# Edge-list graph kernel: the order of TensorE at the seam between x sums and products, skipped zero fills, and one-hots ahead over units

## The diff under test

Five things are changed. The fills of steps 16 and 17 and of steps 1 to 15 stand in conditions of their own; the rows of steps 18 to 24 are filled only if n_s is over 18, otherwise the semaphore is raised at once. POOL's rounds stand twice in its program: for n_s up to 18 they gather from a view of the first 18,432 part rows (and the zero row), else from all. VectorE's one-hots run four groups ahead over the border between units. TensorE takes chunk 26 behind x unit 25, chunk 27 behind x unit 26, and the two turns behind unit 27; ScalarE's `edge_cols` 0 and 1 follow the last `x_out`. TensorE's `dst_before(nhi, 4)` moves behind group 0.

```diff
-SLOTS = 18
+SLOTS, FEW_STEPS = 18, 16
+FEW_ROWS = 3 * (SLOTS * 2 * CG * P + 1)
...
-EDGE_UNITS = 14
+EDGE_ALONE = 25
...
-            for i in range(CIT):
-                with e.If(n_fill <= i):
-                    for g in (i * 2, i * 2 + 1):
-                        e.dma_start(trows[g], ZERO[:, 0:3 * D].unsqueeze(1).to_broadcast([P, CG, 3 * D])).then_inc(s["zfill"], 16)
+            def fill_steps(lo, hi):
+                for i in range(lo, hi):
+                    with e.If(n_fill <= i):
+                        for g in (i * 2, i * 2 + 1):
+                            e.dma_start(trows[g], ZERO[:, 0:3 * D].unsqueeze(1).to_broadcast([P, CG, 3 * D])).then_inc(s["zfill"], 16)
+
+            fill_steps(FEW_STEPS, SLOTS)
+            with e.If(n_fill < FEW_STEPS):
+                fill_steps(1, FEW_STEPS)
+            with e.If(n_fill > SLOTS):
+                fill_steps(SLOTS, CIT)
+            with e.If(n_fill < SLOTS + 1):
+                e.sem_inc(s["zfill"], 32 * (CIT - SLOTS))
...
-            def round_(k, count):
+            def round_(k, count, rows):
...
-                        g.indirect_dma_start(G[:, n % GS, 0:D], None, TB3, bass.IndirectOffsetOnAxis(ap=take[k][:, n:n + 1], axis=0),
+                        g.indirect_dma_start(G[:, n % GS, 0:D], None, rows, bass.IndirectOffsetOnAxis(ap=take[k][:, n:n + 1], axis=0),
...
-            round_(1, n_s2)
-            update_rows(1)
-            round_(2, n_s2)
-            update_rows(2)
-            round_(3, n_e)
+            def rounds(rows):
+                round_(1, n_s2, rows)
+                update_rows(1)
+                round_(2, n_s2, rows)
+                update_rows(2)
+                round_(3, n_e, rows)
+                e.sem_inc(s["pool_tick"], 1)
+
+            with e.If(n_s < SLOTS + 1):
+                rounds(TB3[0:FEW_ROWS, :])
+            with e.If(n_s > SLOTS):
+                rounds(TB3)
...
             for u in range(UNITS):
                 if u + 1 < UNITS:
                     row_ones(u + 1)
-                else:
-                    edge_cols(0)
-                    edge_cols(1)
...
+            edge_cols(0)
+            edge_cols(1)
             n_s = seg_steps(e)
...
-                    for g in range(lo, hi + LAG):
-                        if g < hi:
+                    for g in range(lo + LAG if u else lo, hi + LAG):
+                        if g < CT // 2:
                             build_ones(k, g)
...
-                elif u <= FLAG_UNIT + EDGE_UNITS:
-                    for c in share(UNITS, EDGE_UNITS, u - FLAG_UNIT - 1):
+                elif u < UNITS - 1:
+                    lo = 2 * (u - FLAG_UNIT - 1)
+                    for c in range(lo, lo + 2) if u < EDGE_ALONE else (u + 1,):
                         edge_chunk(c)
                         list_chunk(c)
-                elif u == UNITS - 2:
+                else:
                     edge_turn(0)
                     edge_turn(1)
...
-            dst_before(nhi[:, :], 4)
...
             def list_work(g):
                 v_ = g - LOOK_AT_G
-                if g == 1:
+                if g == 0:
+                    dst_before(nhi[:, :], 4)
+                elif g == 1:
                     first_ranks(5)
```

## The computation

```python
def _edge_conv(x, src, dst, edge_attr, W, b, denom):
    msg = jnp.concatenate([x[src], edge_attr], axis=1) @ W + b
    s = jax.ops.segment_sum(msg, dst, num_segments=x.shape[0])
    return s / denom[:, None]
...
h = _edge_conv(x, src, dst, edge_attr, W0, b0, denom)
outputs = [h]
for W, b in ((W1, b1), (W2, b2), (W3, b3)):
    cat = jnp.concatenate(outputs, axis=1)
    z = _edge_conv(cat, src, dst, edge_attr, W, b, denom)
    outputs.append(z)
return outputs[-1]          # x = layernorm(x + this)
```

## The kernel as it stood

| | us |
|---|---|
| median of the runs (3, from 1001.44 to 1001.55) | 1001.54 |
| profiled execution, its own time | 1003.43 |
| its span, first to last instruction | 1001.6 |
| POOL busy | 703.4 (70%) |
| VectorE (DVE) busy | 685.1 (68%) |
| ScalarE (ACT) busy | 513.0 (51%) |
| TensorE (PE) busy, matmuls | 461.7 (46%) |

### Its profile

The page is one execution under the profiler, slowest core; times in us unless marked ns, Lnnn a source line. Parts: engine busy times, 40 slices in busy tenths (PEclk is TensorE's granted clock), DMA queues, the critical chain, the costliest instruction groups (busy, mean ns, idle before and its releaser), DMA issues.

```text
span 1001.6 us, 13461 instructions
## 1 busy us (share of the span) xinstructions
PE 461.7 (46%) x2876; PEld 344.1 (34%) x2876; DVE 685.1 (68%) x2422; ACT 513.0 (51%) x1350; POOL 703.4 (70%) x652
## 2 busy tenths in 40 slices
PE   2456655777757889977925200540045561000000
PEld 1346553554534556644514200430045551000000
DVE  6888898877866987676566667848669973798000
ACT  7667774756546667665614066425565540276100
POOL 6677776777752777777757387738777873777775
PEclk9555565656557999999858555755557875555555
DMA  6899993999994577655577299948999981654111
GB/s 176 232 292 273 292 305 88 314 327 315 294 371 158 198 245 239 222 193 202 200 227 242 52 269 312 335 125 213 298 344 327 320 274 50 199 162 144 53 50 38
DMA packets 224327, 224.65 MB, mean 224 GB/s; under 512 B 18994, under 2 KB 206251, under 8 KB 224207
## 3 DMA queue, kind: packets, MB, share of 16 engines
q1 hardware_dynamic: 193551, 153.22, 49.1%
q0 software_dynamic: 26336, 44.55, 16.5%
q10 hardware_dynamic: 4320, 25.56, 6.2%
HBM read 116.84 MB, written 132.35 MB: 249 GB/s over the span
## 4 chain that ended last, share of the span: by engine, by line
POOL 16%; DVE 12%; DMA 10%; issue 8%; PE 5%; ACT 2%; DVEq 0%; POOLq 0%; SPq 0%
POOL out_rows L739 6%; POOL part_rows L713 4%; POOL G L700 4%; DVE AC L1642 3%; DMA area<-x_and_z_of_nodes 3%; PE segp L2109 2%; POOL EC L732 2%; DMA G<-part_rows,dsti 2%; DMA G<-part_rows,previ 1%; DMA G<-part_rows,s0r 1%; DVE area L1657 1%; DMA EC<-x_and_z_of_nodes,idx 1%; ACT area L880 1%; DMA out_rows<-area 1%; PE hp L2109 1%
## 5 line engine op out<-in xcount | busy, mean ns | idle before, releaser
L666 POOL DMA_INDIRECT G<-x_in,srci x196 | 210.1, 1072 | 78.5 <-issue 54.5
L676 POOL DMA_INDIRECT x_and_z_of_nodes<-area,sum_rows x140 | 141.4, 1010 | 66.7 <-ACT area L852 36.9
L880 ACT ACTIVATE area<-area,AC 128x128 f32<-128x128 f32 x299 | 117.5, 480 | 43.1 <-DVE AC L1664 43.1
L700 POOL DMA_INDIRECT G<-part_rows,s0r x70 | 78.2, 1118 | 23.6 <-issue 18.6
L818 ACT ACTIVATE UT<-segp,UT 128x1 f32 x168 | 43.9, 261 | 96.5 <-PE segp L1868 72.3
L852 ACT ACTIVATE area<-hp,zero,inv 128x512 f32<-128x512 f32 x72 | 53.3, 775 | 63.5 <-DMA x_and_z_of_nodes<-area,sum_rows 28.7
L2103 PE MATMUL segp<-ZERO 128*128 128x390 f16 (+1 forms) x34 | 14.2, 419 | 150.8 <-DVE EC L1684 143.1
L732 POOL DMA_INDIRECT EC<-x_and_z_of_nodes,idx x58 | 61.8, 1066 | 31.2 <-issue 16.2
L1868 PE MATMUL segp<-SX,G 128*128 128x128 f32 x336 | 80.1, 428 | 3.3 <-ACT SX L794 3.3
L1868 PEld LDWEIGHTS segp<-SX,G 128*128 128x128 f32 x336 | 73.0, 326 | 3.5 <-ACT SX L794 3.5
L873 ACT ACTIVATE AC<-AC,eps 128x13 f32<-128x13 f32 x30 | 9.2, 306 | 126.4 <-DVE AC L1650 122.7
(11 more groups left out here) (471 smaller groups left out, 1527.3 us busy)
## 6 DMA issues: line engine op xcount, KB each, us to landing
part_rows<-area SPq DMA_DIRECT2D x36, 768.0 KB, 4.3
area<-x_and_z_of_nodes SPq DMA_DIRECT2D x30, 832.0 KB, 7.8
x_and_z_of_nodes<-ZERO SPq DMA_DIRECT2D x24, 1024.0 KB
x_and_z_of_nodes<-x_in SPq DMA_DIRECT2D x24, 1024.0 KB
area<-x_in SPq DMA_DIRECT2D x23, 832.0 KB, 8.0
out_rows<-area ACTq DMA_DIRECT2D x23, 832.0 KB, 5.6
part_rows<-ZERO SPq DMA_DIRECT2D x14, 768.0 KB, 10.6
LATE<-x_in SPq DMA_DIRECT2D x7, 832.0 KB, 7.4
```

Of the source, the lines that this page charges most:

```text
L666: g.indirect_dma_start(G[:, slot, 0:D], None, x, bass.IndirectOffsetOnAxis(ap=srci[:, c:c + 1].bitcast(u32), axis=0), bounds_check=last_no ...
L676: g.indirect_dma_start(XZ2, bass.IndirectOffsetOnAxis(ap=sum_rows[:, c:c + 1], axis=0), HS3[:, q % 2, j, 3 * D:4 * D], None, bounds_check= ...
L700: g.indirect_dma_start(G[:, n % GS, 0:D], None, TB3, bass.IndirectOffsetOnAxis(ap=take[k][:, n:n + 1], axis=0), bounds_check=last_part, oo ...
L880: last = a.activation(XLS[b][:, k], XLS[b][:, k], ACT.Identity, bias=shift[:, b, r:r + 1], scale=rs[:, b, r:r + 1])
```

## On the chip

Change in run time: -1.3%.

The changed kernel takes 988.43 us (median of four runs, 984.5 to 991.7) against 1001.49 us before; the ratio is 0.987, its 95% interval 0.985 to 0.990. The forecast was 990.3 us, in a range from 985.5 to 997. It is 13.1 us faster where 11.2 were forecast. The profiled execution took 988.91 us around a span of 987.1.

What follows compares the result with a forecast made beforehand. The product stage was taken as paced by POOL's 140 scatters. An 8.0 us earlier group 5 plus 3.3 in the rounds minus 0.1 gave 11.2 us, so 1001.54 became 990.3 us, range 985.5 to 997.

Steps and rivals of the forecast that it cites:

- Part 1: Skipping 14 fills of unused steps makes VectorE's two register loads of chunk 24 normal: 5.45 us of VectorE, bounds 0 to 5.45.
- Rival A: Loads of chunk 24 stay slow without the fills; 2.8 us gained there, 6.0 with the rounds, 995.5 us; chance 0.14.
- Part 2: Last x units among last chunks: x unit 26 before chunk 27 eats 2.2 of 5.45 us; VectorE's tail moves 3.25 us.
- Part 3: First list step behind group 0: POOL starts 10.2 us earlier, waits 2.3 at group 5, scattered 8.0 us earlier.
- rival D: TensorE's clock low in the product stage: gain used up from 29 us at 1.2 GHz, 1007.9 us at 45; chance 0.06.
- Part 4: One-hots ahead over unit borders in the rounds: ends wait for rows, 1.1 us a round, 3.3 us, bounds 0 to 5.1.
- Rival C: The rounds give nothing, as rows are last or extra one-hots delay the sums: 993.6 us; chance 0.10.
- Part 5: POOL's gathers from fewer rows, rounds held twice in its program: same descriptors, cost 0.1 us, bounds 0 and 3.46.

Runs made afterwards that it cites:

- run with fills out of DRAM: Kernel before, with its 14 fills of steps 18 to 24 read from rows of x in DRAM instead of SBUF's zero tile: 996.62 us, ratio 0.996.
- run with zero matmuls: Changed kernel plus 40 f16 matmuls on zeros in TensorE's wait for the first mark at group 4: 988.61 us.
- two runs with zero matmuls: Changed kernel with 40 zero matmuls at group 4, 988.61 us; with 30 of them and VectorE's list step sooner, 986.05 us.
- Part 4 alone: Kernel before with only the one-hots running ahead over unit borders: 998.72 us, ratio 0.997.
- Part 1 undone: Changed kernel with the 14 fills issued as before: 994.42 us, ratio to the kernel before 0.992.
- Part 1 alone: Kernel before with the fills of steps 18 to 24 skipped and rounds, written once, gathering from the first 18,432 part rows: 995.76 us, ratio 0.992.
- Part 2 undone: Changed kernel with chunks 26 and 27 ahead of x unit 26, turns ahead of x unit 27, ScalarE's copies ahead of last x sums: 990.47 us, ratio 0.987.

## Review

### Why the prediction was right

**Part 1: right in mechanism and size.** Both loads of chunk 24 became normal, and the fills slowed no other load of the two lines (the first load of c0r, 1.287 us in the kernel before, is as slow without fills). 5.45 us were forecast; the part alone gives 6.0 and its removal costs 6.0. Rival A is refuted by every profile without fills. The run with fills out of DRAM adds what the forecast could only suspect: the source in SBUF is what slows the loads. The Trainium skill's sentence (Trainium Architecture — The Big Picture, "What this means for kernel authors") that lanes and DMA ports "can't contend with each other" does not cover an engine's register load from SBUF: 0.956 us grew to 3.746 beside the burst, and with the source moved to DRAM it was 0.953.

**Part 2: the term was mis-sized.** The forecast let x unit 26 eat 2.2 of the 5.45 us and put chunk 27's sum at 296.3 us. It came at 293.79. The forecast hung that sum on the start of chunk 27 on TensorE. It hangs on VectorE's own row: VectorE takes 3.9 us from chunk to chunk and makes this sum straight behind the one before it, and TensorE had 1.30 us of waiting to give ahead of chunk 27 anyway. x unit 26 ran at 2.4 GHz besides, 1.58 us for 12 matmuls instead of 2.91, but that was not needed. In the run with zero matmuls, whose edit comes only later, it ran at 1.2 GHz in the same place, and chunk 27 began 5.53 us behind chunk 26 on TensorE instead of 3.94:

```profile
287.10 0.61 PE L1900 MATMUL lp<-ZERO 128*128 128x512 f16 x1
...
289.51 2.91 PE L1884 MATMUL segp<-SX,G 128*128 128x128 f32 x12
...
292.63 0.57 PE L1900 MATMUL lp<-ZERO 128*128 128x512 f16 x1
```

```profile
293.88 0.32 DVE L1313 TENSOR_TENSOR EC<-EC,lp 128x160 f32 x1 [0.31 <-DVE AC L1336]
```

Chunk 27's sum came 11.8 us after the load of chunk 24, against 11.7 in the changed kernel. x unit 27 was the second thing put too late: it began at 294.25 us and reached its last column at 297.32, 3.96 us after that column's gather at 293.36, where the rows were expected at 299.1 to 301.4. A landing of 5.4 us, taken from round 1, was too long for the gathers of x.

**Part 3: right in kind, 1.7 us too small, and its wait in another place.** The first scatter was forecast at 307.3 and came at 304.95; list_firsts at 310.5, and it came at 308.00. That is the 2.5 us of Part 2. From list_firsts to group 5 it took 25.67 us where 24.9 were forecast, so group 5 came at 333.67 instead of 335.4. The wait of POOL was to be one of 2.3 us at group 5. It was three, 2.7 us together, one group earlier, because the marks are pieces of group 4 on TensorE. The forecast followed VectorE's row only to edge_split(3) and not to the marks that stand between group 4's blocks. It missed the clock too: behind the wait for the first mark TensorE was at 1.2 GHz for the next two blocks. In the two runs with zero matmuls, where the clock held, the way from first mark to group 5 was 1.0 to 1.4 us shorter. This is rival D on a small scale: between first and last scatter TensorE spent 17.1 us at 1.2 GHz instead of 13.7, 3.4 us more, far from the 29 us from which it would have turned the sign.

**Part 4: right in mechanism, its size uncertain.** Near the ends of the rounds TensorE waits for rows, as forecast, and no longer for one-hots. In the means of the profiles the ends became 1.6, 2.6 and 1.3 us shorter, where 1.1 each were forecast. Some of that was given back within the rounds: in the first profile after the change round 3's gathers, first to last, took 100.8 us instead of 98.3. The stretch of the rounds is 4.4 us shorter, against 3.3. Rival C is not borne out by the stretch, though the total of Part 4 alone does not exclude it.

**Part 5: nothing, as forecast.** 988.52 with one copy, 988.43 and 989.05 with two.

**The sum.** Forecast 8.0 + 3.3 - 0.1 = 11.2. In the profiles round 1 starts 9.1 us earlier, the rounds take 5.0 us less and the last stage 0.4 less, 14.5 in the span; the medians differ by 13.1. Both main terms were too small, by 1.1 and 1.7 us, with the same sign; part of the 5.0 us of the rounds is the chance of one profile, since the means give 4.4. That 11.2 came so near to 13.1 is sound for Part 1. For the rest it is in part luck: the wait of POOL (2.3 us forecast, 2.7 measured) came near its size in another place and for another reason than the forecast gave. The prices are not separate, either. By the milestones, undoing Part 1, 2 or 3 costs 5.7, 3.9 and 5.5 us at group 5, 15 together, where all three give 9.4 (61.0 - 51.6). Part 1 gives 5.5 alone; Parts 2 and 3 give 3.9 together and nothing without each other.

### What to carry to other kernels

When a register load or another short access to SBUF is slow once, look at what the DMA queues are reading out of SBUF at that moment; taking such a bulk read away, or giving it a source in DRAM, can pay although nobody waits for the transfer. When two engines hand work to each other at a seam, an instruction moved behind another engine's group brings its gain only if that group is early enough itself: follow both engines' rows down to the next wait of the bottleneck, pieces of side work between its blocks included. And a matmul has two prices: the same 12 took 1.58 or 2.91 us, even in the same place of the same order, so compute a seam with both and see whether the next wait hides the difference, as it did here for x unit 26.

### What the runs showed of the hardware

- A load of four registers from SBUF takes 0.95 us; in the middle of a burst of 14 DMAs of 768 KB each that read from SBUF it takes 3.55 to 3.75 us (the kernel before, Part 4 alone, Part 1 undone). With the same DMAs reading from DRAM it takes 0.95.
- TensorE's granted clock fell from 2.4 to 1.2 GHz at a wait of 4.36 us (0.66 as the mean of the next 5 us), and did not when 3.61 us of zero matmuls filled the wait. At the same place it fell with waits of 3.25, 3.28 and 3.37 us in three other kernels, and stayed up with 3.10 us in the kernel before.
- x unit 26 ran at 2.4 GHz (1.58 us for 12 matmuls) in seven of the eight profiles in which TensorE went through x unit 25, chunk 26 and x unit 26 without a wait, and at 1.2 GHz (2.91 us) in the eighth. Where a wait of 1.30 to 1.41 us stood ahead of chunk 27 just before it (the kernel before, Part 1 alone, Part 4 alone, fills out of DRAM, Part 2 undone), it ran at 1.2 GHz every time. What decides in the first case is not shown.
- One and the same kernel varies by 5 to 13 us between runs; the kernel before ranged from 996.3 to 1009.2 us.
